# Token tiles over two strips (phases of six and eight rows), another turn order, and TensorE's loop unrolled to 24 turns

## What was changed

Three things change together.

1. A pair of strips (14 rows) is cut for everything behind attention into a phase of six rows (three tiles) and a phase of eight rows (four tiles); the even phase leaves the seventh row of its strip to the odd one. `oT`, the attention output, holds two strips. The norm ahead of attention keeps four tiles to a strip. The up products and their activations work on 336 and 448 tokens in turn, where it was 392 each time.
2. The order of the pieces in a turn is another on every engine, and so is the ring of banks; TensorE's list has 12 changes of shape in a turn, where it had 15. Products with `parts=2` (two column groups of 64 instead of one of 128) are now up0 to up3, up5, up10, up11, k0 and q0, where they were up5, up6 and q0.
3. TensorE's loop holds 24 turns to an iteration and runs 5 times; those of the other engines hold two.

```diff
+LOOP = 2
+PE_SPAN = 24
+PHASE = TP * (TILES - 1)
+def tiles(odd):
+    return TILES - 1 + odd % 2
...
-        oT = sb("oT", [128, CHUNKS, TOKENS])
+        oT = sb("oT", [128, CHUNKS, 2 * T + SLOT - SIDE])
...
-        def turns(eng, turn):
-
-            for d in range(-DEPTH, 1):
-                turn(d)
-            with eng.Fori(1, STRIPS - DEPTH) as d:
-                turn(d)
+        def turns(eng, turn, span=2):
+
+            for d in range(-DEPTH, LOOP):
+                turn(d, d % 2)
+            with eng.Fori(LOOP, STRIPS - DEPTH, span) as d:
+                for n in range(span):
+                    turn(d + n if n else d, LOOP + n)
...
-            def out_project(i):
+            def out_project(i, odd):
                 pe.wait_ge(oT_done, (i + 1) * PAIRS)
                 ps = take(i, "out")
-                for t in range(TILES):
+                for t in range(tiles(odd)):
                     for c in range(CHUNKS):
-                        for lanes, tokens in halves(t):
+                        for lanes, tokens in halves(t, PHASE * (odd % 2)):
...
-                product(ps[:, 0:T], lambda h: w1_hl[h][:, n * 128:(n + 1) * 128],
-                        lambda h: tT[h][:, 0:T], parts).then_inc(up_filled, 1)
+                product(ps[:, 0:tiles(odd) * TP], lambda h: w1_hl[h][:, n * 128:(n + 1) * 128],
+                        lambda h: tT[h][:, 0:tiles(odd) * TP], parts).then_inc(up_filled, 1)
...
-                for t in range(TILES):
+                for t in range(tiles(odd)):
                     for j in range(EC):
...
-                if p == 0 and not first(i):
-                    dve.wait_ge(out_filled, i)
+                if p == 0 and not (isinstance(i, int) and i < 2):
+                    dve.wait_ge(out_filled, i - odd % 2)
```

More of the change, by code:

```diff
@@ L301, in _, with load_x @@
                     sp.dma_start(posr[at:at + WS, :].rearrange("p (r c) -> p r c", c=WS), near).then_inc(consts_in, 16)
[L303 to L304 removed]
+            def load_x(s, odd):
                 if first(s):
@@ L324, in value_blocks, with store, turn @@
                 spread_values()
-            def store(s):
-                a, b = rows(out, s)
+            def store(s, odd):
                 sp.wait_ge(acc_done, (s + 1) * E)
-                move(pieces(acc, a, b), stored, False)
-            def turn(d):
+                move(phase_pieces(acc, out, s, odd), stored, False)
+            def turn(d, odd):
+                if valid(d + 4):
+                    load_x(d + 4, odd + 4)
                 if valid(d + 2):
                     value_blocks(d + 2)
-                    load_residual(d + 2)
-                if valid(d + 4):
-                    load_x(d + 4)
+                    load_residual(d + 2, odd + 2)
                 if valid(d):
-                    store(d)
+                    store(d, odd)
             turns(sp, turn)
-            sp.wait_ge(stored, STRIPS * 4 * 16)
+            sp.wait_ge(stored, STRIPS * 3 * 16)
         @block.tensor
@@ L388, in first_norm, with second_norm @@
                 transpose_tiles(take(s, "T1"), xhat, rolls).then_inc(T1_filled, 1)
-            def second_norm(s):
+            def second_norm(s, odd):
                 pe.wait_ge(that_done, s + 1)
-                transpose_tiles(take(s, "T2"), that, flat).then_inc(T2_filled, 1)
+                ps = take(s, "T2")
+                for t in range(tiles(odd)):
+                    ins = nc.tensor.transpose(ps[0:C, t * TP:t * TP + LANES], that[:, t, :], flat[:, :])
+                ins.then_inc(T2_filled, 1)
             def keys(s, c, parts=1):
@@ L461, in out_project, with gate_scores @@
                 ins.then_inc(out_filled, 1)
-            def gate_scores(s):
+            def gate_scores(s, odd):
                 ps = take(s, "gate")
                 pe.wait_ge(tT_done, s + 1)
-                for t in range(TILES):
+                for t in range(tiles(odd)):
                     for a, b in ((0, 0), (0, 1), (1, 0)):
@@ L476, in ffn_up, with ffn_down @@
                     pe.wait_ge(tT_done, s + 1)
-                product(ps[:, 0:T], lambda h: w1_hl[h][:, n * 128:(n + 1) * 128],
-                        lambda h: tT[h][:, 0:T], parts).then_inc(up_filled, 1)
-            def ffn_down(s, e):
+                product(ps[:, 0:tiles(odd) * TP], lambda h: w1_hl[h][:, n * 128:(n + 1) * 128],
+                        lambda h: tT[h][:, 0:tiles(odd) * TP], parts).then_inc(up_filled, 1)
+            def ffn_down(s, odd, e):
                 ps = take(s, f"down{e}")
                 pe.wait_ge(gelu_done, s * UP + (e + 1) * EC)
-                for t in range(TILES):
+                for t in range(tiles(odd)):
                     for j in range(EC):
@@ L504, in _, with turn @@
             pe.wait_ge(bias_built, 1)
-            def turn(d):
-                if valid(d + 3):
-                    keys(d + 3, 0)
-                    keys(d + 3, 1)
-                    queries(d + 3, 2)
-                    keys(d + 3, 2)
+            def turn(d, odd):
+                if valid(d + 2):
+                    scores(d + 2, 2)
+                if valid(d + 1):
+                    turn_probs(d + 1, 6)
+                if valid(d + 3):
+                    first_norm(d + 3)
+                if valid(d + 1):
+                    turn_probs(d + 1, 7)
+                if valid(d):
+                    ffn_up(d, odd, 4)
+                if valid(d + 2):
+                    scores(d + 2, 3)
+                if valid(d):
+                    ffn_down(d, odd, 0)
+                    ffn_up(d, odd, 5, 2)
+                if valid(d + 1):
+                    attend(d + 1, 3)
+                if valid(d + 3):
+                    keys(d + 3, 0, 2)
+                    queries(d + 3, 0, 2)
+                if valid(d):
+                    ffn_down(d, odd, 1)
+                if valid(d + 3):
+                    keys(d + 3, 1)
+                if valid(d):
+                    ffn_up(d, odd, 6)
+                if valid(d + 3):
+                    queries(d + 3, 1)
+                if valid(d):
+                    ffn_up(d, odd, 7)
                 if valid(d + 2):
@@ L515, in turn @@
                 if valid(d):
-                    ffn_up(d, 4)
+                    ffn_up(d, odd, 8)
+                if valid(d + 2):
+                    turn_probs(d + 2, 2)
+                if valid(d + 3):
+                    keys(d + 3, 2)
+                if valid(d):
+                    ffn_up(d, odd, 9)
+                if valid(d + 3):
+                    queries(d + 3, 2)
+                if valid(d + 1):
+                    out_project(d + 1, odd + 1)
+                if valid(d):
+                    ffn_down(d, odd, 2)
+                if valid(d + 3):
+                    values(d + 3, 0)
+                if valid(d + 2):
+                    turn_probs(d + 2, 3)
                 if valid(d + 3):
@@ L660, in down_copy, with normalise @@
                 act.wait_ge(down_done, n + 1)
-                copy(yb[e][:, :, :], mm[bank(f"down{e}")][0:LANES, 0:TILES * C].rearrange(
+                copy(yb[e][:, 0:tiles(odd), :], mm[bank(f"down{e}")][0:LANES, 0:tiles(odd) * C].rearrange(
                     "p (t c) -> p t c", c=C)).then_inc(yb_done, 1)
-            def normalise(dst, src, rs, shift, ready, done, s):
+            def normalise(dst, src, rs, shift, ready, done, s, count=TILES):
                 act.wait_ge(ready, s + 1)
-                for t in range(TILES):
+                for t in range(count):
                     ins = nc.scalar.activation(dst[:, t, :], src[:, t, :], ACT.Identity, bias=shift[:, t:t + 1],
@@ L691, in _, with turn @@
             act.wait_ge(halved, 1)
-            def turn(d):
-                if valid(d + 3):
-                    exponentials(d + 3, 0)
-                if valid(d + 1):
[L697 to L702, removed]
+            def turn(d, odd):
+                if valid(d + 2):
+                    exponentials(d + 2, 0)
+                    exponentials(d + 2, 1)
+                if valid(d):
+                    gate_exponentials(d, odd)
+                if valid(d + 1):
+                    probT_copy(d + 1, 6)
+                    probT_copy(d + 1, 7)
+                if valid(d + 3):
+                    xT_copy(d + 3)
+                if valid(d):
+                    gelu(d, odd, 4)
+                    down_copy(d, odd, 0)
+                    gelu(d, odd, 5)
+                if valid(d + 3):
+                    query_copy(d + 3, 0)
+                    key_copy(d + 3, 0)
+                if valid(d):
+                    down_copy(d, odd, 1)
+                if valid(d + 3):
+                    key_copy(d + 3, 1)
+                if valid(d):
+                    gelu(d, odd, 6)
+                if valid(d + 3):
+                    query_copy(d + 3, 1)
+                if valid(d):
+                    gelu(d, odd, 7)
+                if valid(d + 2):
+                    probT_copy(d + 2, 0)
```

(88 more changed lines are left out.)

368 lines of the change are left out of this document (151 added, 217 removed), and 10 rows, old and new, of the table RING.

## What the kernel has to compute

```python
def _L0_conv_ref(x, w_qkv, pos_emb, w_out, b_out):     # shifted window attention, 7x7 windows, 12 heads of 32
    x = jnp.roll(x, shift=(-3, -3), axis=(1, 2))
    q, k, v = (win(t) for t in jnp.split(x @ w_qkv.T, 3, axis=-1))       # (B, heads, 64 windows, 49, 32)
    dots = jnp.einsum('bhwid,bhwjd->bhwij', q, k) * scale + pos_emb[...] + masks
    attn = jax.nn.softmax(dots, axis=-1)
    out = jnp.einsum('bhwij,bhwjd->bhwid', attn, v)     # back to (B, 56, 56, 384)
    out = out @ w_out.T + b_out
    return jnp.roll(out, shift=(3, 3), axis=(1, 2))

def _L0_ffn_ref(x, gate_w, gate_b, w1, b1, w2, b2):    # 4 experts, hidden 384, the best 2 weighted
    probs = jax.nn.softmax(x @ gate_w + gate_b)
    masked = ...                                        # top 2, renormalised
    h = jax.nn.gelu(jnp.einsum('bsd,edh->ebsh', x, w1) + b1, approximate=False)
    y = jnp.einsum('ebsh,ehd->ebsd', h, w2) + b2
    return jnp.einsum('bse,ebsd->bsd', masked, y)

x = x + _L0_conv_ref(_ln_c(x), ...)                     # both norms are over the 96 channels
t = _to_tokens(x)
t = t + _L0_ffn_ref(_ln_t(t), ...)
```

## Baseline

| what | before |
|---|---|
| time, median of 3 runs | 4164.49 us (4162.78 to 4166.99) |
| the profiled execution's own time | 4165.57 us |
| its span in the trace | 4163.7 us |
| TensorE matmul busy | 4093.7 us, 98% |
| VectorE busy | 3406.9 us, 82% |
| ScalarE busy | 3297.8 us, 79% |
| GpSimd busy | 2123.4 us, 51% |
| granted TensorE clock, mean | 0.993 of full |
| DMA, mean | 63 GB/s |

### Profiler output for the unedited kernel

How to read it: one execution, slowest core, us unless ns; L and a number is a source line. 1 busy time by engine, 2 the same in 40 slices (tenths; PEclk the granted TensorE clock), 3 DMA queues, 4 the chain that set the end, 5 groups by cost and what they waited for, 6 DMA issues and landing times. The chain is left out here.

```text
span 4163.7 us, 216337 instructions
## 1 busy us (share of the span) xinstructions
PE 4093.7 (98%) x85892; PEld 3300.2 (79%) x85892; DVE 3406.9 (82%) x8870; ACT 3297.8 (79%) x6268; POOL 2123.4 (51%) x2446
## 2 busy tenths in 40 slices
PE   5999999999999999999999999999999999999998
PEld 3788888888888888888888888888888888888876
DVE  6888888888888888888888888888888888888884
ACT  3787888788788878888887888788788878888885
POOL 1455455555555555554555455455555555554554
PEclk8999999999999999999999999999999999999999
DMA  2233223322332332233233223322322332233231
GB/s 65 59 61 74 59 58 69 68 58 60 74 61 58 65 72 58 59 72 64 58 62 74 59 58 69 67 58 60 74 60 58 65 71 58 59 72 63 58 64 38
DMA packets 315779, 262.63 MB, mean 63 GB/s; under 512 B 183531, under 2 KB 315499, under 8 KB 315724
## 3 DMA queue, kind: packets, MB, share of 16 engines
q1 hardware_dynamic: 312824, 260.22, 31.0%
q10 hardware_dynamic: 2900, 1.61, 0.2%
HBM read 41.12 MB, written 19.27 MB: 15 GB/s over the span
## 5 line engine op out<-in xcount | busy, mean ns | idle before, releaser
L686 ACT ACTIVATE hT<-mm,drop 128x392 f32<-128x392 f32 x1536 | 853.6, 587 | 431.6 <-PE mm L367 409.4
L486 PE MATMUL mm<-w2s,hT 128*64 128x96 f32 x24576 | 1084.2, 246 | 0.9 <-ACT hT L686 0.9
L486 PEld LDWEIGHTS mm<-w2s,hT 128*64 128x64 f32 x24576 | 1050.0, 137 | 20.5 <-ACT hT L686 1.6
L1033 POOL TENSOR_TENSOR yb<-yb,b2s 128x384 f32<-128x384 f32 x512 | 547.6, 1070 | 500.6 <-ACT yb L607 500.6
L795 DVE SCALAR_TENSOR_TENSOR prob<-ps_s,score_scale,bias 128x588 f32<-128x588 f32 x512 | 421.8, 824 | 247.8 <-PE ps_s L424 220.6
L1007 POOL TENSOR_TENSOR ve<-mv,eps 128x4 f32<-128x4 f32 x256 | 51.6, 202 | 1102.6 <-DVE mv L773 1102.6
L1041 POOL TENSOR_TENSOR yb<-yb,gate 128x384 f32<-128x384 f32 x512 | 421.7, 834 | 356.8 <-DVE gate L905 356.8
L367 PE MATMUL mm<-tT_high,w_high 97*128 97x392 f16 (+1 forms) x1792 | 517.5, 337 | 5.7 <-ACT hT L686 2.8
L367 PE MATMUL mm<-tT_high,w_low 97*128 97x392 f16 (+1 forms) x1792 | 506.6, 329 | 0.0
L367 PE MATMUL mm<-tT_low,w_high 97*128 97x392 f16 (+1 forms) x1792 | 506.3, 329 | 0.0
L816 DVE TENSOR_TENSOR prob<-prob,rowinv 128x588 f32<-128x588 f32 x512 | 483.9, 945 | 17.7
(11 more groups left out here) (125 smaller groups left out, 7969.2 us busy)
## 6 DMA issues: line engine op xcount, KB each, us to landing
vd<-v SPq DMA_DIRECT2D x512, 384.0 KB, 5.6
x_in<-in_x SPq DMA_DIRECT2D x384, 42.0 KB
xr<-in_x SPq DMA_DIRECT2D x384, 42.0 KB
out<-acc SPq DMA_DIRECT2D x384, 42.0 KB
x_in<-in_x SPq DMA_DIRECT2D x128, 21.0 KB
xr<-in_x SPq DMA_DIRECT2D x128, 21.0 KB
out<-acc SPq DMA_DIRECT2D x128, 21.0 KB
w1s<-in_w ACTq DMA_DIRECT2D x1, 576.0 KB
```

The source lines that it names most:

```text
L486: ins = nc.tensor.matmul(ps[lanes, t * C:(t + 1) * C], hT[:, e * EC + j, tokens], w2s[:, e * EC + j, :], start=(j == 0), stop=(j == EC - 1))
L686: nc.scalar.activation(hT[:, n, 0:T], mm[bank(f"up{n}")][:, 0:T], ACT.Gelu, scale=drop[:, 1:2]).then_inc(gelu_done, 1)
L1033: nc.gpsimd.tensor_tensor(yb[e][:, :, :], yb[e][:, :, :], b2s[:, e:e + 1, :].broadcast_to([LANES, TILES, C]), ALU.add).then_inc(biased_don ...
```

## Expected

TensorE, busy 98% of the span, was taken to bound the kernel. Savings of 165 and 35 us sum to 200 us, so 3965 us; about 10 us given back makes 3975 us, range 3935 to 4050 us.

## Measured

New time over old: 0.9867, so faster.

The changed kernel takes 4108.53 us (median of 4 runs, 4103.54 to 4120.73), the kernel before 4165.74 us in the same comparison: 0.9867 of it, 95% interval 0.9844 to 0.9890. It is faster, by 57 us where some 190 us were forecast.

What follows compares the result with a forecast made beforehand.

Steps and rivals of the forecast that it cites:

- Seven tiles for eight: TensorE's down products, output projection and gate: an eighth saved, 1.29 us a turn, 165 us over 128 turns.
- Three changes of shape fewer: TensorE's matmul order: each change of shape costs about 0.09 us, so 0.27 us a turn, 35 us in all.
- The longer loop: TensorE's loop: removes nothing visible in the steady turn, counted as 0.
- I give back about 10 us: Shorter turns: VectorE has little room in the short ones, so some waits appear on TensorE, about 10 us.
- A case for the other side: New order makes TensorE wait for VectorE's softmax or ScalarE's copies, say 2 us a turn: about 4215 us; slower 0.04.

## Looking back

### Why the prediction was right in its direction and wrong in its size

The changed kernel took 4108.5 us, the kernel before 4165.7 us; the prediction had been 3975 us, with a range from 3935 to 4050 us.

**The main cause of the outcome.** TensorE's work of a turn fell from 31.75 us to a mean of 30.25 us (29.34 and 31.16 us by turns), which is worth about 190 us over the kernel. Some 140 us of it were given back. The transfers that rearrange the attention values (four of 384 KB for each strip) ended 0.6 us ahead of need before, and end 2.0 us too late (median) in every second turn after: 52 turns with such a gap lost 106 us. TensorE's loop, too long now to be held, lost 27 us at its four jumps back, and all other turns 16 us. With the bytes of those transfers cut to a quarter (three windows of four are not moved), and nothing else changed, the kernel took 3993.0 us. With TensorE's loop of 24 turns then made one of 120, without a jump back, it took 3970.3 us, with 11 us lost against undisturbed turns.

**Seven tiles for eight: right.** The prediction counted 1.29 us a turn for the down products, the output projection and the gate. With the phases undone and all else kept, an undisturbed turn took 31.59 us, so the phases give 1.34 us.

**Three changes of shape fewer: too large.** The count was 3 x 0.09 = 0.27 us a turn; order, ring and loop together gave 31.75 - 31.59 = 0.16 us in undisturbed turns, some 14 us less over the kernel. The 0.16 us also hold the new ring and the nine products in two column groups, where there were three, so the price of a change of shape wasn't measured apart.

**The longer loop: counted as 0, and wrong.** The prediction asked what the longer loop removes and not what it costs. In the kernel before the timeline shows no gap where a turn begins anew, and it fetched 43 packets of instructions of 16 KB in the whole run: its loop, one turn of 671 matmuls and 671 weight loads, was held near the engine. The changed kernel has bodies of at least two turns, because the phases alternate, and fetched 690 packets. One turn of before has 1342 matmuls and weight loads, two of after have 2622. By the Trainium skill, "Runtime: NRT & Kernel Launch", section "Instruction fetch mechanics", TensorE's instruction memory holds 2048 instructions and is refilled in blocks of 16 KiB. The counts of packets agree. Each jump shows a gap of about 3 us, and with a loop of two turns, 59 jumps cost 184 us of gaps and the kernel took 4304.5 us. The same section of the Trainium skill names a stall at a taken branch out of the held pages, and these gaps agree. With 24 turns four jumps are left. Such a turn takes 35.5 to 36.6 us where its neighbours take 29.34 us, 27 us in all. Part of that is the clock: behind the gap at 909.8 us the granted clock was a mix of the 2.4 and 1.2 GHz levels, 0.65 in the 6.5 us below.

```profile
core 0: us, PE busy (x) PEld busy (x) DVE busy (x) ACT busy (x) POOL busy (x), PEclk, DMA share, GB/s
906.00:913.50 7.50, 4.41 (x100) 3.14 (x101) 3.42 (x8) 3.73 (x8) 4.80 (x6) 0.85 0.08 22
913.50:920.00 6.50, 6.50 (x134) 5.89 (x135) 3.21 (x7) 2.75 (x5) 0.80 (x1) 0.65 0.14 32
```

**"I give back about 10 us": the step that failed most.** This term stood for all waiting in the shorter turns; 149 us were lost against undisturbed turns, 27 of them at the jumps. It looked at VectorE alone. VectorE did keep up: in the kernel with quartered transfers and no jump it followed turns of 30.25 us with TensorE busy 98% of the span. The chain that did not fit runs through SyncE and the DMA engines, and no row of the waits of before showed it, as hardly any engine waited for it then (ScalarE 2.4 us in all). In the kernel before, the transfers started 1.1 us behind attention's last product and the last landed 0.6 us ahead of the end of the next strip's first value product, whose copy needs them. After the change they start 2.6 to 3.7 us behind attention in most of the turns behind an eight-row phase (median 2.7). The store of four pieces that SyncE issues ahead of them is not what changed, as every turn of before had it; new is the load of x, which SyncE's list now has ahead of the transfers and had behind them. They also land more slowly, 10.7 us behind the first issue where it was 10.0, and the way to that product is 0.35 us shorter. So they land 2.0 us too late (median), ScalarE stands up to 3.3 us (119.0 us in all), and TensorE's up product behind it up to 2.1 us. 52 turns lost 106 us in this way, the half clock behind some of the longer gaps in it.

**Why the late transfers could not simply be moved.** With them first in SyncE's queue and the store behind them, TensorE's waits for them went, but VectorE waited 929 us for x, and the kernel took 4912.8 us. With a second buffer, and the transfers issued 8 us or more ahead of attention's end, ScalarE's wait went as well, but the kernel took 4136.7 us: TensorE then stalled without a releaser, 61.7 us ahead of scores and 31.3 us ahead of down products, and of the stalls ahead of scores all lay in the 28% of the time in which those transfers run. With a quarter of the bytes in that same kernel the time was 3994.8 us. So the transfers hold up TensorE in two ways: by landing late, and, where they run beside its short products, without any semaphore. The second way is the fetch of instructions. The stall falls inside groups of products with ready data; each of the 115 stalls over 0.3 us ends 1.3 to 1.8 us behind the end of an instruction packet; packets that start beside the full-size transfers start 31 matmuls later (median) than with a quarter of the bytes; and the kernel before, which fetches next to nothing, has no gap of this kind ahead of any scores or down products, though the same transfers run beside half of its scores. At what point fetch and transfers meet was not measured; once started, the instruction packets took a median of 1.0 to 1.1 us with or without the transfers beside them.

**Why removing the jumps alone gave 4 us and not 27.** With the loop of 120 turns and full transfers the kernel took 4104.5 us, within the scatter of the changed kernel's 4108.5. The turns behind a jump had no late blocks, since the gap had given the transfers time; without jumps TensorE's waits for the copy of that first value product rose from 47.7 to 59.7 us. With the transfers out of the way the same edit gave 3993.0 - 3970.3 = 23 us.

**A case for the other side.** Phases undone, but with the new order and the loop of 24 turns, the kernel was slower than before, 4189.3 us: 0.16 us a turn were won, and stalls at the jumps and ahead of the scores (40 us) were lost. The phases are then worth 4189.3 - 4108.5 = 81 us of time, and the 57 us are what is left of them.

### What to carry to other kernels

When one engine is busy 98% of the span, ask of each other chain how much later than needed it arrives, and not only whether it shows a wait: a transfer that nobody waits for in the kernel before may have little to spare (0.6 us here), and a new order of the queue that issues it, or a shorter turn, spends it. Count the instructions of a loop body against the instruction packets on the page; a body that stops being held costs its jumps and makes the engine sensitive to every large transfer beside its shortest instructions. And price a removed gap only after the next wait in line is known: 27 us of lost turns were worth 4 us with it and 23 us without.

### What the runs showed of the hardware

- A body of one turn, 1342 matmuls and weight loads, was not fetched again at each pass (0.70 MB in all); one of two turns, 2622 of them, was fetched at each pass (12.45 MB), as was one of 24 (11.30 MB).
- A jump back in TensorE's program ahead of short matmuls took a gap of 3.0 to 3.3 us in the changed kernel, and up to 3.63 and 2.83 us in a row in the kernel with the phases undone.
- TensorE's stalls for instructions end 1.3 to 1.8 us behind the end of a 16 KB instruction packet (all 115 stalls over 0.3 us in the steady part of the kernel with the second buffer).
- Transfers of 384 KB, four at a time, stall TensorE's short products while its program is fetched from memory: 142 us of a kernel of 4137 us went with three quarters of their bytes.
- Cut to a quarter (loop without a jump), the transfers took 2.2 us from issue to landing (median), at full size 6.7 us in the changed kernel.
